# A state-space layer and a gated feed-forward on eight cores: weight casts issued on waits for TensorE's progress

## The diff under test

Before, GpSimd issued one cast in every step from step 1 on, held back only by the limit of four in flight and by its other work. Now it issues one at every fourth step while the state-space tiles run: the first once the first input tile is split, each later one once TensorE has finished `s` projection groups. The remaining 28 follow the loop; the first of them at once, and each later one after two more gate/up groups (a chunk has four).

```diff
             for s in range(S_END):
-                if s >= 1 and n_cast < HC + HC // 2:
+                if s % 4 == 0 and s < S_FF:
+
+                    if s >= 4:
+                        e.wait_ge(s_proj, s)
+                    else:
+                        e.wait_ge(s_ulo, 4)
                     cast(n_cast)
                     n_cast += 1
...
             for c in range(n_cast, HC + HC // 2):
+
+                if c > n_cast:
+                    e.wait_ge(s_gu, 2 * (c - n_cast))
                 cast(c)
```

## The program it belongs to

```python
lam = sigmoid(einsum('btd,nd->btn', u, Wl) + bl)
Bu  = einsum('btd,nd->btn', u, Wb)
h_t = lam_t * h_{t-1} + Bu_t                      # along t
x   = layernorm(u + einsum('btn,dn->btd', H, Wc) + u * Dp)
h   = silu(x @ wg.T) * (x @ wu.T)                 # wg, wu, wd: int32 / 127
out = layernorm(x + h @ wd.T)
```

## Baseline

| | before |
|---|---|
| median of 3 runs | 1375.69 us (1373.78 to 1384.39) |
| the profiled execution: time | 1375.67 us |
| the profiled execution: span of its slowest core | 1374.1 us |
| TensorE matmuls | 1228.6 us, 89% of the span |
| VectorE, ScalarE, GpSimd | 323.5, 170.2, 95.8 us |
| DMA, hardware queue | 137.91 MB, 31.7% of 16 engines' span |
| DMA, software queue (the casts) | 18.88 MB, 11.1% of 16 engines' span |

### Profiler output for the unedited kernel

The page is one execution under the profiler, slowest core; times in us unless marked ns, Lnnn a source line. Parts: engine busy times, 40 slices in busy tenths (PEclk is TensorE's granted clock), DMA queues, the critical chain, the costliest instruction groups (busy, mean ns, idle before and its releaser), DMA issues.

```text
span 1374.1 us, 14211 instructions; the slowest of 8 cores (1360.0 to 1374.1 us)
## 1 busy us (share of the span) xinstructions
PE 1228.6 (89%) x5583; PEld 564.8 (41%) x5696; DVE 323.5 (24%) x333; ACT 170.2 (12%) x175; POOL 95.8 (7%) x124
## 2 busy tenths in 40 slices
PE   6600998898599999999989999999999999999997
PEld 2200444444344444444434444444444444444443
DVE  3201346675421111111101101221212121201111
ACT  3101122221021111111100000011111111100000
POOL 1100004434200000000000000000000000000000
PEclk9855999899899999999999999999999999999999
DMA  7999248669531011110166667110111112066763
GB/s 229 126 119 145 85 135 199 161 143 219 162 130 45 33 42 36 34 44 34 60 230 183 183 215 217 59 47 31 47 31 46 31 46 77 4 214 217 211 203 117
DMA packets 56176, 157.69 MB, mean 115 GB/s; under 512 B 6256, under 2 KB 6256, under 8 KB 54768
## 3 DMA queue, kind: packets, MB, share of 16 engines
q1 hardware_dynamic: 54960, 137.91, 31.7%
q0 software_dynamic: 1152, 18.88, 11.1%
HBM read 154.67 MB, written 39.85 MB: 142 GB/s over the span
## 4 chain that ended last, share of the span: by engine, by line
PE 79%; DMA 9%; another core or an unknown queue 5%; issue 3%; DVE 2%; POOL 1%; ACT 1%; SPq 0%; DVEq 0%; POOLq 0%; ACTq 0%
PE pp L356 47%; PE pp L421 23%; PE pp L311 7%; DMA xb<-u_main 3%; DMA uf<-ut_pre 2%; DMA x_s<-xb 1%; DMA xt_s<-xs 1%; DMA wd<-wd_s 1%; DVE u_lo L506 1%; ACT u_hi L435 0%; PE pp L330 0%; SPq L181 0%; DVE stat L517 0%; PE pp L340 0%
## 5 line engine op out<-in xcount | busy, mean ns | idle before, releaser
L356 PE MATMUL pp<-X,wgu 128*128 128x512 bf16 x3009 | 662.1, 380 | 3.3
L356 PEld LDWEIGHTS pp<-X,wgu 128*128 128x128 bf16 x3072 | 301.1, 98 | 362.2 <-issue 1.8
L421 PE MATMUL pp<-wd,hh_hi 128*128 128x512 bf16 x752 | 226.3, 381 | 6.9 <-DMA wd<-wd_s 6.1
L421 PE MATMUL pp<-wd,hh_lo 128*128 128x512 bf16 x754 | 226.3, 380 | 0.7
L311 PE MATMUL pp<-u_hi,w_hi 128*128 128x512 bf16 x247 | 97.5, 395 | 93.1 <-DVE u_lo L506 92.7
L534 DVE TENSOR_TENSOR hhf<-g_sb,pp 128x1024 f32<-128x1024 f32 x48 | 58.6, 1221 | 470.0 <-PE pp L356 470.0
L421 PEld LDWEIGHTS pp<-wd,hh_hi 128*128 128x128 bf16 x768 | 75.3, 98 | 97.6 <-issue 7.7
L421 PEld LDWEIGHTS pp<-wd,hh_lo 128*128 128x128 bf16 x768 | 75.4, 98 | 91.6 <-issue 1.7
L311 PE MATMUL pp<-u_lo,w_hi 128*128 128x512 bf16 x252 | 99.5, 395 | 0.7 <-issue 0.2
L311 PE MATMUL pp<-u_hi,w_lo 128*128 128x512 bf16 x253 | 99.5, 393 | 0.4 <-issue 0.2
L448 ACT ACTIVATE g_sb<-pp 128x1024 f32<-128x1024 f32 x48 | 49.2, 1024 | 377.2 <-PE pp L356 377.2
(11 more groups left out here) (37 smaller groups left out, 327.5 us busy)
## 6 DMA issues: line engine op xcount, KB each, us to landing
wd<-wd_s SPq DMA_DIRECT2D x192, 256.0 KB, 3.2
wgu<-wgu_s SPq DMA_DIRECT2D x48, 512.0 KB, 3.8
wgu_s<-wgu POOLq DMA_DIRECT2D x24, 512.0 KB, 18.6
uf<-ut_pre SPq DMA_DIRECT2D x16, 512.0 KB, 11.1
uf<-ut_main SPq DMA_DIRECT2D x16, 512.0 KB, 4.6
xb<-u_main SPq DMA_DIRECT2D x16, 512.0 KB, 8.6
x_s<-xb SPq DMA_DIRECT2D x16, 512.0 KB, 9.3
xb<-x_s SPq DMA_DIRECT2D x16, 512.0 KB, 6.1
```

What stands on the lines that cost most here:

```text
L356: t = e.matmul(gu_bank(m, j), wgu[i % NW][:, o:o + P], x_rhs(j % 2, dc, lo), start=dc == 0 and lo == 0, stop=dc == DC - 1 and lo == 1)
L421: t = e.matmul(dn_bank(m, p, 2 * c + half), h[:, o:o + P], wd[w % NWD][:, half * 512:(half + 1) * 512], start=hc == 0 and i == 0, stop=hc ...
```

## Expected

The prediction took TensorE, 89% busy, to bound the kernel, so only its standstills could give anything. It summed 1375.7 - 75.6 (input split) - 15 (transposes) + 1 (gate/up) = 1286 us, range 1270 to 1308 us.

## On the chip

Run time went down by 4.6%.

The kernel became faster: 1314.9 us (1311.5 to 1315.2) against 1375.7 us, a ratio of 0.9535 with a 95% interval of 0.9468 to 0.9602. That is 61 us, where 90 were forecast, and the time lies 7 us above the range. The profiled execution took 1314.9 us, the span of its slowest core 1312.6 us (core 6, as before). In some executions of the kernel before and of variants of either kernel the cores of one whole die ran at a mean clock of 0.80 to 0.91 and the time was 1447 to 1605 us; these are left out of every figure here.

The account below looks back on a forecast made before the run.

Parts of the forecast that it names:

- The 75.6 us of the input wait: TensorE's longest wait for the low half of the input split, near the start, caused only by loads; all 75.6 us go.
- Half of the 30.1 us that TensorE waits for rows to transpose: Transposes beside the rest of the casts and layer-norm loads and stores: 15 us saved, the store before buffer reuse keeping part.
- One us for the gate/up stage: Gate/up: two casts take about 10 of a chunk's 14 us, weight loads issued 28 us ahead fit; 1 us added.
- The way to a slower kernel: Gate/up start: burst of casts starves weight loads, 8 us in each of 14 chunks, adding 112 us, giving 1397 us.

## Review

### Why the prediction was right in kind and wrong in size

The main cause of the gain: while the state-space tiles run, casts are issued one per tile and no longer back to back, and TensorE's wait for the split of the input falls from 92.7 to 16.6 us, since the worst input load lands after 12.7 us and not after 93.9. That is 76.1 us; the span lost 61.5, since a new wait of 19.8 us came up and smaller terms moved. With the pacing of these eight casts alone, the later ones unpaced, the wait stayed away as well, at 19.4 us.

**The 75.6 us of the input wait, taken off whole: right.** It measured 76.1, and the reason given, loads sharing the DMA engines with casts, is borne out: with casts cut to one in flight, or to small pieces, the loads landed within 16 us and the wait fell to about 17.5 us. These two cures gained only 20 us and nothing, for a reason of their own. They slow the casts, and GpSimd's in-order program has 19 casts ahead of the first product of the input with `1 + Dp`, which the layer norm needs: it started at 188 to 190 us, and TensorE waited 54 to 56 us behind it. In the kernel before this queue held nothing up. Its 19 casts were out by 110.7 us, and GpSimd then stood idle for 93.6 us until the product's own load had landed, which SyncE issued only at 197.6 us, as its program is tied to the progress of the splits (120.1 us in the changed kernel). The change takes the casts off the loads without putting them in the product's way, and the product starts at 128.3 us. The forecast did not ask what casts in that queue can cost, and here it did not have to. GpSimd's timelines of the kernel before (last cast, first product) and of the changed one (first product):

```profile
110.24 0.49 POOL L270 DMA_DIRECT2D wgu_s<-wgu  x1 [4.38 <-DMA wgu_s<-wgu]
204.28 2.35 POOL L296 TENSOR_TENSOR xb<-xb,dpb 128x1024 f32<-128x1024 f32 x1 [93.56 <-DMA xb<-u_main]
```

```profile
128.29 2.74 POOL L301 TENSOR_TENSOR xb<-xb,dpb 128x1024 f32<-128x1024 f32 x1 [22.22 <-DMA xb<-u_main]
```

**Half of the 30.1 us that TensorE waits for rows to transpose, 15 us: too much.** These waits fell by 8.7 us, to 21.4. The half was a guess with no row behind it; in the chain of waits of the changed kernel one store of transposed rows still takes 11.7 us, and its buffer is not written again before it has landed.

**One us for the gate/up stage: the step that failed.** The prediction set two casts, about 10 us, against a chunk of 14 us, and a weight load issued 28 us ahead against a worst landing of 21.1 us, and concluded that it fits. TensorE waited 19.8 us. The first comparison was right: with the later casts moved back by two chunks the same two casts per chunk left no wait on any core. The second was wrong on both sides. The load that was waited for went out 20 us ahead, as SyncE first stood 5.5 us at the wait of a store in front of it, and it landed after 39.7 us. What the step missed is the start of the stage: the waits of the first casts were already met when GpSimd came to them, so three went out within 2 us at 289 us, and a 2 MB store went ahead of the weight load at 296 us in the same queue and took 38.9 us. The 21.1 us was no weight load at all but the landing of a cast; the worst weight load of the kernel before took 17.1 us, with no such burst or store beside it. With the store moved behind the loads a wait of 6.0 and 12.5 us stayed on the two cores near full clock (18.4 and 14.0 us before that move), so the burst alone makes a wait; what the store adds to it stays open. The store alone makes none: in the kernel before the same store went just ahead of the same load as the last cast landed, and the load took 8.8 us.

**The way to a slower kernel, weight loads starved by casts: the right mechanism at the wrong size.** It was put at 112 us; it cost 19.8. With the 28 later casts unpaced the wait was 54.9 to 71.0 us by core and the kernel took 1371.8 us, so the waits on gate/up progress are what kept the gain.

**1286 us** is about where cores at full clock end once that wait is removed: with the later casts moved back by two chunks they ended at 1280 to 1295 us. That it comes so near is partly luck, as the slowest of them was at 1288 or later in every execution and the gain at the transposes had been put too high. The kernel still took 1316 to 1318 us on two chips, since in every execution at least one pair of cores had its TensorE clock lowered, in the traced ones to 0.81 for about 160 us. Of the 29 us missed, then, 19 are the weight wait and 6 the transposes; another 2 are busy time of the matmuls (1231.0 us for 1228.6).

### What to carry to other kernels

Background copies can cost twice: they share the DMA engines with loads that are waited for, and they stand in the program of the engine that issues them, where a cure that slows them brings the second cost out; look for both before pricing a cure of one. When a copy is paced on progress, look at what the counters already hold when its engine arrives: a wait that is already met is no wait, and the copies come as a burst exactly at a stage boundary, where stores and first loads are queued. And take a landing time only from the same transfer in a stretch with the same traffic: a view by tile name can mix in other transfers.

### What the runs showed of the hardware that was not expected

The clock of TensorE was lowered for pairs of neighbouring cores (0 and 1, 2 and 3, 4 and 5, 6 and 7; one to three pairs, changing between executions), to 0.81 where a trace shows it, which is neither of its two levels of 0.50 (1.2 GHz) and 1.00 (2.4 GHz). On core 2 of the changed kernel with its 28 later casts moved back by two chunks it stayed at 0.81 from about 280 to 440 us and rose to 1.00 while the same work went on. Ahead of it TensorE had waited 5.9 us for rows to transpose and then ran at 0.50 from 270 to 275 us; core 0 of the same execution, which came out at 1.00, had waited 6.2 us in the same place and then ran at 0.60. What set the two apart is not shown. These are the windows of core 0 and then of core 2:

```profile
270.00:275.00 5.00, 2.83 (x11) 2.16 (x12) 3.85 (x5) 1.49 (x2) 0.00 (x0) 0.60 0.00 2
275.00:280.00 5.00, 5.00 (x18) 1.99 (x17) 1.95 (x2) 0.21 (x1) 0.79 (x2) 0.72 0.26 107
280.00:285.00 5.00, 5.00 (x29) 2.77 (x28) 2.58 (x4) 1.01 (x1) 0.00 (x0) 1.00 0.00 0
...
270.00:275.00 5.00, 4.73 (x15) 2.91 (x17) 3.53 (x6) 1.01 (x1) 0.79 (x2) 0.50 0.00 2
275.00:280.00 5.00, 5.00 (x22) 2.17 (x21) 0.94 (x1) 0.00 (x0) 0.00 (x0) 0.89 0.26 105
280.00:285.00 5.00, 5.00 (x25) 2.50 (x23) 3.25 (x5) 1.01 (x1) 0.77 (x2) 0.83 0.00 0
```

The stretch costs a core about 26 us: 1310.7 to 1314.7 us against 1284.1 to 1288.5 in one execution. The Trainium skill, page "TensorE: Matmul & The Clock Gate", section "Part 1: The HAM clock gate", knows a third level of 13/16 that a limiter of peak current sets for a whole die for as long as the load lasts. The level agrees with the 0.81 here; the rest does not: in the execution shown one pair of either die had it while the other pair ran at 1.00, and it ended in the midst of the stage.
